# Last two batches' mix from 16-bit pieces turned by DMA, and sixteen pairs of feed-forward units instead of thirteen

### What is the reference?

```
def _L0_xattn_ref(teacher_logits, teacher_features, Wq, bq, Wk, bk):
    query = einsum('bnc,dc->bnd', teacher_features, Wq) + bq        # d = 128
    key = einsum('bnc,dc->bnd', teacher_features, Wk) + bk
    attention = softmax(einsum('bnd,bmd->bnm', query, key), axis=-1)
    return einsum('bln,bmn->blm', teacher_logits, attention)        # the "mix"

def _L0_ffn_ref(x, gate_w, up_w, down_w, gate_s, up_s, down_s):     # 1408 inner columns
    g = einsum('th,ih->ti', x, gate_w) * gate_s
    u = einsum('th,ih->ti', x, up_w) * up_s                         # weights are -1, 0 or 1
    return einsum('ti,hi->th', silu(g) * u, down_w) * down_s

x = x + tanh(g_xattn[0]) * _L0_xattn_ref(layernorm(x), ctx_1024, Wq, bq, Wk, bk)
x = x + tanh(g_ffn[0]) * _L0_ffn_ref(layernorm(x), gate_w, up_w, down_w, gate_s, up_s, down_s)
```

### Which lines change?

In batches 2 and 3 TensorE no longer transposes the attention. ScalarE and GpSimd split attention (scaled by 2 to the 14th) and the normalised x (scaled by 512) into fp16 pieces in rows, DMA transposes them, and `mix16` makes the mix of 48 fp16 products per batch, all high-by-high products first. Batch 2's x is normalised before batch 1's attention is copied, the scores of batch 3 come between the second and the third tile of batch 1's mix, and the divisions of batches 2 and 3 go to VectorE. `gate_up(0)` comes after all mixes. In the second part, units 11 to 42 run as 16 pairs across batch borders, beside 12 singles; the sums of weights and rows, the splits and the row scaling are given new places for it.

```diff
-PAIRED = {1: 4, 2: 0, 3: 0}
+FIRST16 = 2
+ATT = 2.0 ** 14
+STATS = (0, 2, 1, 3)
...
+FIRST_PAIR, AFTER_PAIRS = 11, 43
...
-LAG3 = NU + 3
+LAG3 = NU - 1
...
         def pair_of(n):
-            b, i = n // NU, n % NU
-            if b in PAIRED and PAIRED[b] <= i <= NU - 2:
-                return sum((NU - 1 - PAIRED[a]) // 2 for a in range(1, b)) + (i - PAIRED[b]) // 2
-            return None
+            return (n - FIRST_PAIR) // 2 if FIRST_PAIR <= n < AFTER_PAIRS else None
...
+                for piece, done, landed in ((HI, hi, hi_in), (LO, lo, lo_in)):
+                    for h in range(2):
+                        sp.wait_ge(done, (b - FIRST16) * 2 + h + 1)
+                        sp.dma_start(turned_rows[b - FIRST16][:, piece, 2 * h:2 * h + 2, :, :].rearrange("p t k l -> p (t k) l"),
+                                     rows[:, piece, 2 * h:2 * h + 2, :].rearrange("p t m -> p (t m)"),
+                                     transpose=True).then_inc(landed, DMA)
+            def turn_x(b):
+                if b == FIRST16:
+                    for c in range(1, B):
+                        sp.wait_ge(ctx_lo[c], 1)
+                turn_tiles(b, x_rows, x_turned, x_rows_hi, x_hi_in, x_rows_lo, x_lo_in)
+            def turn_attention(b):
+                if b > FIRST16:
+                    sp.wait_ge(mix_done, FIRST16 * T)
+                turn_tiles(b, a_rows, a_turned, attn_hi, attn_hi_in, attn_lo, attn_lo_in)
             def turn_rows(b):
...
+            turn_attention(2)
+            turn_attention(3)
+            turn_x(3)
             turn_rows(0)
...
+            def mix16(b):
+                xT16, aT16 = x_turned[b - FIRST16], a_turned[b - FIRST16]
+                for steps, last_of_mix in ([(HI, HI)], False), ([(HI, LO), (LO, HI)], True):
+                    for t in range(T):
+                        if not last_of_mix:
+                            pe.wait_ge(x1_added, (b - 1) * T + t + 1)
+                        for n, (xp, ap) in enumerate(steps):
+                            if t == 0:
+                                pe.wait_ge(attn_hi_in if ap == HI else attn_lo_in, (b - FIRST16 + 1) * 2 * DMA)
+                                pe.wait_ge(x_hi_in if xp == HI else x_lo_in, (b - FIRST16 + 1) * 2 * DMA)
+                            for k in range(T):
+                                last = MM(slot[:, t, :], xT16[:, xp, t, k, :], aT16[:, ap, :, k, :],
+                                          start=(not last_of_mix and k == 0), stop=(last_of_mix and n == 1 and k == T - 1))
+                        if last_of_mix:
+                            last.then_inc(mix_done, 1)
             def gate_up(n):
...
             project(2)
-            for b in range(B):
+            for b in range(FIRST16):
                 turn_attention(b, 0)
-                if b < B - 1:
-                    scores(b + 1)
-                else:
-                    gate_up(0)
+                scores(b + 1)
                 turn_attention(b, 1)
                 mix(b, (0, 1))
                 if b == 0:
                     project(3)
+                else:
+                    scores(b + 2)
                 mix(b, (2,))
                 if b == 0:
                     pe.wait_ge(prods_summed, 1)
                     pe.wait_ge(exp_done, T + 3)
                     MM(sc[:, 2, 0:1], ones[:, :], prod_sum[:, 0:1], start=True, stop=True).then_inc(bound_total, 1)
                 mix(b, (3,))
+            for b in range(FIRST16, B):
+                mix16(b)
+            gate_up(0)
             for n, p in steps():
...
                 A(work[:, t, :], work[:, t, :], ACT.Copy, scale=rinv[:, t:t + 1]).then_inc(attn_ready, 1)
+            def attention_hi(b, h):
+                act.wait_ge(attn_ready, b * T + 2 * h + 2)
+                if b > FIRST16:
+                    act.wait_ge(attn_hi_in, 2 * DMA)
+                    act.wait_ge(attn_lo_in, 2 * DMA)
+                A(a_rows[:, HI, 2 * h:2 * h + 2, :], work[:, 2 * h:2 * h + 2, :], ACT.Copy).then_inc(attn_hi, 1)
+            def normal_x(b):
+                act.wait_ge(x_shift_ready, b - FIRST16 + 1)
+                if b > FIRST16:
+                    act.wait_ge(mix_done, FIRST16 * T)
+                for t in range(T):
+                    A(x_normal[b - FIRST16][:, t, :], X[:, b * T + t, :], ACT.Identity, bias=nb[:, b * T + t:b * T + t + 1],
+                      scale=rs[:, t:t + 1]).then_inc(x_normed, 1)
+            def normal_x_hi(b, h):
+                act.wait_ge(x_normed, (b - FIRST16 + 1) * T)
+                if b == FIRST16:
+                    act.wait_ge(xt_lo, FIRST16 * T)
+                else:
+                    act.wait_ge(x_hi_in, 2 * DMA)
+                    act.wait_ge(x_lo_in, 2 * DMA)
+                A(x_rows[:, HI, 2 * h:2 * h + 2, :], x_normal[b - FIRST16][:, 2 * h:2 * h + 2, :], ACT.Copy).then_inc(x_rows_hi, 1)
             def turned_hi_half(b, h):
...
+            turned_hi_half(0, 0)
+            x_hi(0, 2)
+            x_hi(0, 3)
+            context_hi(3)
+            turned_hi_half(0, 1)
+            for t in range(T):
+                exp(1, t)
+            for t in range(T):
+                divide(1, t)
+            project_hi(3, Q)
+            project_hi(3, K)
+            for t in range(T):
+                x_hi(1, t)
+            normal_x(2)
+            turned_hi_half(1, 0)
+            normal_x_hi(2, 0)
+            normal_x_hi(2, 1)
+            turned_hi_half(1, 1)
+            for t in range(T):
+                exp(2, t)
+            attention_hi(2, 0)
+            attention_hi(2, 1)
+            for t in range(T):
+                exp(3, t)
+            attention_hi(3, 0)
+            attention_hi(3, 1)
+            normal_x(3)
+            normal_x_hi(3, 0)
+            normal_x_hi(3, 1)
+            norm(0)
+            norm_hi(0, 0)
+            norm_hi(0, 1)
+            for u in range(AHEAD + 1):
+                weights_hi(u)
...
             def inverse_sums(b, t, n):
                 dve.wait_ge(exp_done, b * T + t + n)
-                V.reciprocal(rinv[:, t:t + n], rsum[:, t:t + n]).then_inc(inv_ready, n)
+                sums = rsum
+                if b >= FIRST16:
+                    sums = rsmall
+                    V.tensor_scalar(rsmall[:, t:t + n], rsum[:, t:t + n], 1.0 / ATT, None, ALU.mult).then_inc(sums_small, n)
+                    dve.wait_ge(sums_small, (b - FIRST16) * T + t + n)
+                V.reciprocal(rinv[:, t:t + n], sums[:, t:t + n]).then_inc(inv_ready, n)
...
+            def normal_x_shift(b):
+                dve.wait_ge(rstd_ready, STATS.index(b) + 1)
+                V.scalar_tensor_tensor(out=nb[:, b * T:(b + 1) * T], in0=mv[:, :, 0], scalar=-1.0, in1=rs[:, :],
+                                       op0=ALU.mult, op1=ALU.mult).then_inc(x_shift_ready, 1)
...
             def x1(b, t):
                 dve.wait_ge(mix_done, b * T + t + 1)
                 row = X[:, b * T + t, :]
-                V.scalar_tensor_tensor(out=row, in0=slot[:, t, :], scalar=s1[:, b * T + t:b * T + t + 1],
+                c = b * T + t if b < FIRST16 else FIRST16 * T
+                V.scalar_tensor_tensor(out=row, in0=slot[:, t, :], scalar=s1[:, c:c + 1],
                                        in1=row, op0=ALU.mult, op1=ALU.add).then_inc(x1_added, 1)
...
+            turned_lo_half(0, 0)
+            for t in range(T):
+                row_max(1, t)
+            turned_lo_half(0, 1)
+            row_stats(0, range(T))
+            mean_scale(0)
+            inverse_sums(1, 0, 2)
+            row_stats(2, (0,))
+            inverse_sums(1, 2, 2)
+            mix_scale(0)
+            V.tensor_scalar(s1[:, FIRST16 * T:FIRST16 * T + 1], tg[:, 0:1], 1.0 / (ROWS * ATT), None,
+                            ALU.mult).then_inc(mix_scale_ready, 1)
+            V.tensor_tensor(prod[:, 0, :], scales[:, GATE, :], scales[:, UP, :], ALU.mult).then_inc(prods, 1)
+            dve.wait_ge(prods, 1)
+            V.scalar_tensor_tensor(out=prod[:, 1, :], in0=prod[:, 0, :], scalar=1.0, in1=prod[:, 0, :],
+                                   op0=ALU.mult, op1=ALU.mult, accum_out=prod_sum[:, 0:1]).then_inc(prods_summed, 1)
+            x1(0, 0)
+            row_stats(2, (1, 2))
+            x1(0, 1)
+            project_lo(3, Q)
+            project_lo(3, K)
+            row_stats(2, (3,))
+            mean_scale(2)
+            x1(0, 2)
+            dve.wait_ge(bound_total, 1)
+            V.tensor_scalar(bound[:, 0:1], sc[:, 2, 0:1], TINY, None, ALU.max).then_inc(bound_kept, 1)
+            normal_x_shift(2)
+            x1(0, 3)
+            turned_lo_half(1, 0)
+            for t in range(T):
+                row_max(2, t)
+            turned_lo_half(1, 1)
+            row_stats(1, (0, 1))
+            inverse_sums(2, 0, 2)
+            divide(2, 0)
+            divide(2, 1)
+            row_stats(1, (2, 3))
+            inverse_sums(2, 2, 2)
+            divide(2, 2)
+            divide(2, 3)
```

(137 more changed lines are left out.)

279 lines of the change are left out of this document (108 added, 171 removed).

### What did one profiled run look like?

One profiled execution on the slowest core, in us unless ns is written; L12 is line 12 of the kernel. 1 busy time (PEld: TensorE's weight loads), 2 busy tenths in 40 slices (PEclk: granted clock), 3 DMA queues, 4 the chain that ended last, 5 costly groups with the idle time before them and its releaser, 6 DMA issues.

```text
span 304.8 us, 4622 instructions
## 1 busy us (share of the span) xinstructions
PE 296.4 (97%) x1746; PEld 199.4 (65%) x1746; DVE 236.7 (78%) x391; ACT 159.9 (52%) x243; POOL 78.9 (26%) x65
## 2 busy tenths in 40 slices
PE   7999999999999999999999999999999999999992
PEld 7688888886844444444477765777776677777641
DVE  3779879797856788877888887697887479788764
ACT  3797559977445656645536437264543323255320
POOL 1337433534100001002333551064336000410030
PEclk9999999999999999999999999999999999999997
DMA  7912990391204489003290441030732100030004
GB/s 261 426 74 60 419 385 0 72 230 79 98 5 147 165 167 280 3 0 69 52 220 6 94 87 29 2 70 4 136 71 84 56 0 3 0 140 1 0 2 144
DMA packets 34634, 31.56 MB, mean 104 GB/s; under 512 B 30256, under 2 KB 30512, under 8 KB 33200
## 3 DMA queue, kind: packets, MB, share of 16 engines
q1 hardware_dynamic: 34320, 30.69, 34.6%
q10 hardware_dynamic: 288, 0.52, 0.5%
HBM read 19.67 MB, written 4.19 MB: 78 GB/s over the span
## 4 chain that ended last, share of the span: by engine, by line
PE 81%; DVE 7%; ACT 4%; DMA 4%; POOL 2%; issue 1%; SPq 0%; DVEq 0%
PE sc L441 26%; PE slot L484 24%; PE sc L433 20%; PE slot L415 7%; DMA craw<-ctxT 2%; DMA xraw<-xT 2%; DVE st L836 1%; PE slot L370 1%; POOL xs L1223 1%; DVE mixT L857 1%; ACT xn L636 1%; DVE qk_mem L818 1%; ACT work L610 1%; DVE nmax L823 1%; POOL rs L1233 1%
## 5 line engine op out<-in xcount | busy, mean ns | idle before, releaser
L484 PE MATMUL slot<-W,hid 128*128 128x512 f16 x346 | 92.1, 379 | 0.0
L433 PE MATMUL sc<-rows,W 128*128 128x512 f16 x288 | 65.0, 379 | 0.0
L736 ACT ACTIVATE hid<-work 128x512 f16<-128x512 f32 x44 | 27.7, 630 | 58.7 <-DVE work L1015 31.6
L441 PE MATMUL sc<-rows,W_sums 128*128 128x256 f16 x416 | 53.9, 273 | 0.0
L441 PEld LDWEIGHTS sc<-rows,W_sums 128*128 128x128 f16 x416 | 40.7, 98 | 15.8
L433 PEld LDWEIGHTS sc<-rows,W 128*128 128x128 f16 x288 | 28.1, 98 | 33.8 <-issue 0.3
L484 PEld LDWEIGHTS slot<-W,hid 128*128 128x128 f16 x346 | 33.8, 98 | 21.2
L415 PE MATMUL slot<-mixT,xs 128*128 128x512 f32 x192 | 45.1, 392 | 0.1
L1020 DVE TENSOR_TENSOR hid<-work,hid 128x512 f16<-128x512 f32 x44 | 31.1, 715 | 12.4 <-ACT hid L736 11.8
L415 PEld LDWEIGHTS slot<-mixT,xs 128*128 128x128 f32 x192 | 35.7, 188 | 7.5 <-DVE mixT L857 0.3
L441 PE MATMUL sc<-rows,W 128*128 128x256 f16 x312 | 40.4, 273 | 0.0
(11 more groups left out here) (116 smaller groups left out, 375.3 us busy)
## 6 DMA issues: line engine op xcount, KB each, us to landing
wraw<-wu SPq DMA_DIRECT2D x8, 768.0 KB, 4.7
xraw<-xT SPq DMA_DIRECT2D x4, 1024.0 KB, 5.6
X<-x SPq DMA_DIRECT2D x4, 1024.0 KB, 10.7
out<-xraw SPq DMA_DIRECT2D x3, 1024.0 KB, 3.9
up_sum<-wu SPq DMA_DIRECT2D x3, 768.0 KB, 4.7
craw<-ctxT SPq DMA_DIRECT2D x3, 512.0 KB, 6.8
out<-xraw SPq DMA_DIRECT2D x3, 256.0 KB, 2.7
craw<-ctxT ACTq DMA_DIRECT2D x2, 256.0 KB, 3.7
```

Source lines behind the costliest of these rows:

```text
L433: last = MM(sc[:, (GATE_BANK, UP_BANK)[m], :], gate_up_weight(i, m, k), rows.rearrange("p e t l -> p (e t) l"), start=(k == 0 and ap == HI ...
L441: last = MM(sc[:, bank, j * H:(j + 1) * H], weight(n + j, which, k), rows_block(n // NU, ap, slice(blk, blk + 1))[:, 0, :, k, :], start=(j ...
L484: return MM(slot[:, t, :], hid16[:, hp, n % T, t * P:(t + 1) * P], down_weight(n), start=(n % NU == 0 and hp == HI), stop=(stop and hp == LO))
L736: A(hid16[:, HI, n % T, :], hid[:, n % 2, :], ACT.Copy).then_inc(hid_hi, 1)
```

### What were the times without the change?

| | us |
|---|---|
| time, median of 3 runs | 305.15 (304.9 to 305.63) |
| the profiled execution's own time | 306.5 |
| its span | 304.8 |
| TensorE matmul busy | 296.4 (97%) |
| VectorE busy | 236.7 (78%) |
| ScalarE busy | 159.9 (52%) |
| GpSimd busy | 78.9 (26%) |

### Faster or slower?

New time over old: 1.0405, so slower.

The changed kernel took 318.24 us (median of 4 runs, 315.92 to 318.86) against 305.39 us before, a ratio of 1.0405 with a 95% interval of 1.0371 to 1.0438. It is 12.9 us slower; the time lies above the range.

What follows compares the result with a forecast made beforehand. TensorE was taken to bound the kernel: 7.1 us saved (298 us alone) against waits of 8 us put the time slightly above before. Predicted 306.0 us, range 301.5 to 309.0; slower 0.50, within 0.2% 0.14.

Steps and rivals of the forecast that it cites:

- Work saved on TensorE: Last two batches: 32 transposes dropped, 3.5 us, and 96 mix products in 16 bits, 1.2 us.
- VectorE's list by its work: Operations ahead of the add freeing `slot`'s third tile: about 16 us from 46.4 us, add's end near 63 us.
- The step that failed first: VectorE's list before the third tile, summed from single durations: maxima 0.62 us, divisions about 0.4, small operations some 3.
- The second failed step: TensorE's waits for third and fourth tiles, charged some 5 us and 1.6 us, with no term for the clock.
- The pairs: Second part: three more pairs at 9.56 us against 10.36 for two singles, 2.4 us saved; VectorE's closer work counted as nothing.
- ScalarE's normalisation: Batch 2's x normalised on ScalarE, 2.9 us, ahead of a copy: batch 1's mix starts some 1.5 us late.
- The strongest way to the other side: VectorE finishes its list early, third and fourth tiles hardly wait, half of 8 us remains: 302 us; faster given 0.36.

### Why was the prediction wrong?

I predicted 306.0 us, slightly slower, and the kernel took 318.24 us, against 305.39 us before. The direction was right and the size was not: two causes of the loss were not in the sum, and most of a gain that was in it was lost again.

**The main cause.** In the mixes VectorE's list of work, not TensorE, sets the time: row statistics, row maxima, divisions and the adds that free tiles of `slot`. TensorE stood 8.5 us ahead of batch 2's third tile and 1.4 us ahead of its fourth, each time for such an add. Part of the list's time is not work: GpSimd's subtractions for the low piece of attention (2.1 us each) held up VectorE's operations beside them. With those subtractions cut to four columns the kernel took 311.73 us, 6.5 us less, and the third tile started at 63.5 us in place of 68.4; with the eight divisions put back on ScalarE alone it took 312.29 us, 6.0 us less. With the subtractions and eight row statistics cut short it took 308.56 us.

**Work saved on TensorE.** I counted 4.7 us for 32 transposes and for 96 mix products in 16 bits. For the products that held: with TensorE's waits filled by 48 products whose results nobody uses, 84 of the mix products took 18.1 us, 0.216 us each. The transposes' 3.5 us were not measured apart, but the sum below closes with them.

**VectorE's list by its work.** I summed it from single durations to about 16 us and put the end of the third tile's add near 63 us, which gave a wait of some 5 us. With GpSimd's subtractions cut short the list took 17.1 us, that add ended at 62.67 + 0.74 = 63.4 us, and TensorE waited 4.9 us. The sum of work was about right, and so was the cause of the wait.

**The step that failed first: an operation's duration was taken to be its own.** With GpSimd's subtractions beside them, two operations on four columns took 2.04 and 2.06 us (0.23 and 0.16 before), and two divisions took 2.40 us where two others took 0.88. That is 5.2 us. Without these holds the third tile started 5.0 us sooner and the wait was 4.9 us in place of 8.5; the rest is that TensorE itself came to the wait 1.4 us sooner there. Row maxima beside the same kind of GpSimd operation kept their 2.47 us. The Trainium skill, SBUF — State Buffer, section SBUF: two separate sides, says that VectorE and GpSimd share a pair of ports that one of them holds for its whole instruction, and that VectorE wants it for operations with two SBUF inputs or in a two-port mode. By that rule the trace agrees: the operation of 2.06 us has two SBUF inputs and ends with GpSimd's, while the maxima read PSUM.

The trace of the kernel before had one such hold, off the critical path:

```profile
68.57 3.73 POOL L1223 TENSOR_TENSOR xs<-xraw,xs 128x512 fp32r<-128x512 f32 x3
...
71.50 0.84 DVE L994 TENSOR_SCALAR usc<-small 128x11 f32<-128x11 f32 x1
```

An operation on 11 columns took 0.84 us and ended, at 72.34 us, with GpSimd's row (72.30). In the changed kernel, with only a GpSimd operation on four columns beside it, the same one took 0.16 us.

**The second failed step: the clock was held at full speed.** I charged the waits only with their own length. But the granted clock, 1.00 before the waits, was 0.50 from 68.4 to 70.3 us behind the wait of 8.5 us, 0.64 from 71.7 to 80 us, and 0.77 in the 7.4 us of batch 1's mix behind a wait of 2.0 us; 0.50 is the level of 1.2 GHz, 1.00 that of 2.4 GHz, and the values between are means of both. Products took some 5.6 us longer for it. With 48 useless products in the waits for the third and fourth tile, the 84 that follow took 18.1 us in place of 21.1, and the kernel 315.69 us, 2.5 us less. The Trainium skill, TensorE: Matmul & The Clock Gate, section HAM oscillation — how this bites in real kernels, tells of the same pattern, an array that falls to the lower clock in a wait and starts the next burst slow; this trace agrees with the 84 products at 21.1 us behind the wait and 18.1 us without it.

Not all of the 5.6 us is lost time. The 1.8 us in batch 1's mix only took the place of waiting, since VectorE's add sets the start of batch 2's third tile; and they come and go: of seven traces with that wait of 2 us, four had the low clock behind it and three did not.

**The pairs.** I counted 2.4 us for three more pairs and nothing against them. Behind the second single unit only 0.4 us was won (220.65 to 220.26 us). The first two pairs took 10.30 and 10.22 us in place of 9.56: one waited 0.6 us for sums of weights, and row scaling came late in the next. I had counted nothing for VectorE's closer work there, as its results are needed several products later; that step failed by 1.4 us. Another 0.5 us went in the second single unit, which took 5.71 us in place of 5.18 and waited 0.4 us inside for `hid`. I had seen that the first single unit's gate and up products would have nothing left to hide behind, and had not priced it: it cost these 0.5 us and a wait of 0.5 us ahead of the second unit. No kernel with the pairs alone was run.

**ScalarE's normalisation.** I expected batch 1's mix 1.5 us late because batch 2's x is normalised ahead of a copy. It waited 2.0 us, for the low piece behind that copy, and started 1.4 us later than before.

**The strongest way to the other side** was that VectorE would get through its list early enough. With VectorE relieved of GpSimd's hold and of about 4 us of statistics the kernel still took 308.56 us, with 3.6 us of such waits left.

Together: waits of 12.3 us and 5.6 us at the low clock, less 4.7 us of work and a start 0.8 us earlier, make 12.4 of the 12.7 us by which the second single unit starts later. The forecast had waits of 8.1 us, nothing for the clock, and 2.4 us won behind that unit where 0.4 us was.

### What carries over to other kernels?

Moving work off a busy engine gained nothing here, because a second engine, busy for 19.5 of the 20 us from 50 to 70 us, then frees the buffers. Add up that engine's list up to each release, in time order, and move single items to an engine that stands still (here eight divisions, worth 6.0 us, of which the hold on one of them is a part). In that list, charge a short operation of the kinds held here (TENSOR_SCALAR, and SCALAR_TENSOR_TENSOR with two SBUF inputs) with the whole rest of a long GpSimd operation beside it; row maxima were not held, nor was a RECIPROCAL (0.17 us at 65.03 us, beside GpSimd's subtraction of 64.84). And a long wait on TensorE can be charged again at the low clock behind it: here some 3.8 us behind the waits of 8.5 and 1.4 us.

### What was not expected of the hardware?

- A VectorE operation on 128x4 elements took 2.04 us beside a GpSimd subtraction of 128x1024 and 0.25 us when that subtraction was cut to a few columns; a one-input operation (TENSOR_SCALAR) is held up as well as one with two inputs.
- Bringing the two adds forward by 7 us moved the third tile from 68.4 to 61.1 us, and the time by 0.85 us only, which is within the noise.
- 48 extra products of 512 columns in the waits did not make the kernel slower: its median was 2.5 us lower.
- Behind a wait of 2 us, 24 products took 7.4 us in four traces and 5.75 us in three, with no edit to these products or to what they wait for.
